# Two pairs of normalisations run as one stream each, and the experts' inputs are masked on GpSimd

## The chip, the cores and the metric

One core of one Trainium2 chip. The metric is the device time of one execution in microseconds (us), the median of several runs.

## The reference

A vision and text model in one kernel: patch embedding of four 224x224 images, two window-attention blocks, a small recurrent text encoder, a selective state-space layer (Mamba) over the joined sequence, and a mixture of experts. What the change touches is the normalisation, which stands in many places, and the last layer:

```python
def _layer_norm(x, g, b, eps=1e-05):
    m = jnp.mean(x, -1, keepdims=True)
    v = jnp.mean((x - m) ** 2, -1, keepdims=True)
    return (x - m) / jnp.sqrt(v + eps) * g + b

def _L0_ffn_ref(x, Wg, bg, W1, b1, W2, b2):
    B, S, D, E, H, K = (4, 1024, 64, 8, 128, 2)
    gate_scores = x @ Wg + bg
    _, idx = jax.lax.top_k(gate_scores, K)
    mask = jax.nn.one_hot(idx, E, dtype=x.dtype).sum(axis=-2)
    xf = x.reshape(-1, Dv)
    mf = mask.reshape(-1, E)
    h = jax.nn.gelu(jnp.einsum('td,edh->teh', xf, W1) + b1[None], approximate=False)
    y = jnp.einsum('teh,ehd->ted', h, W2) + b2[None]
    out = jnp.einsum('ted,te->td', y, mf)
    return out.reshape(Bv, Sv, Dv)
...
h = h + _L0_attn_ref(_layernorm(h), ...)
h = h + _L0_ffn_ref(_layernorm(h), ...)
```

Every expert's result counts for a token only where the expert is one of the token's two best by score. The layer runs on 4 x 3168 tokens of 64 channels.

## The kernel before, in words

The state lies in two tiles x and y of 128 partitions by 6336 columns: 64 channels of two batches on each half of the partitions. All stages go over it in 16 chunks (NCH) of 396 columns (CH). Each stage is a block: the engines start it together and meet at its end, and within it they are ordered by counting semaphores and by the order written out for each engine.

**A normalisation** (`crossed_norm`, L97) is one such block. Per chunk TensorE subtracts the mean (centre, L156) into one of six PSUM buffers (UX) and, three chunks later (LAG), forms the variance from the squares (L161). The squares come from ScalarE (L194) for every third chunk, else from a copy on VectorE (L179) and a multiplication on GpSimd (L213). ScalarE takes Ln and Exp (L199, L204), VectorE scales (L174), and GpSimd applies gain and offset (L221). Where the result is added into another tile (`plus`), ScalarE squares all chunks, VectorE applies gain and offset (L184) and GpSimd adds (L218). A chunk's centre product waits until the chunk six back is scaled (L147), and on ScalarE the Exp of chunk c-4 stands behind the square of chunk c and the Ln of chunk c-3. In the opening, the normalisation after the patch embedding (y to x, L1749) is followed directly by the first one of the first window block (x to y, L1751). At the end, the one that closes the state-space layer (`plus=x`, L1772) is followed by one small block that makes two constant matrices for the experts (L1779, L1780), and by the last normalisation, without gain (x to y, L1782).

**The experts** (`experts`, L1509) are the last block. The head of a chunk (L1560): a score product on TensorE (L1563), its copy to SBUF with the bias on ScalarE (L1629), a product that forms all pairwise differences (L1568), the comparisons on VectorE (L1648, L1651), a product that counts for each expert how many beat it (L1571), and from that rank two masks on VectorE: `left`, 1 where the expert is left out (L1657), and `pick`, 1 where it is chosen (L1658). Then for each of 8 experts the up-projection (L1581: two products of 64 rows, one for each half), a small bf16 product with `left` (L1584) that adds -2^40 for left-out tokens, so that GELU gives 0, GELU on ScalarE (L1636) and, two experts later, the down-projection (L1596), summed in PSUM over the experts. A product of `pick` with b2 opens the sum (L1593). VectorE adds the sum to x (L1677), TensorE transposes it (L1604), VectorE copies it out (L1664), and SP's queue stores it (L1685). TensorE's order is a written one: up(c, ex), down of two experts before, the head's parts for chunk c+1 after experts 1, 3 and 5, and the transposes of chunk c-1 after expert 4. The weights come in one transfer (L1769) ahead of the feed-forward `mlp` (L226), whose up-projection (L251) and down-projection (L263) have the experts' shapes.

The state-space layer before it also uses DRAM to spread rows over partitions: SP writes them (L1156), waits (L1161) and reads them back spread (L1161, L1166).

Of the kernel before, what the change touches and what calls it, by code (L numbers as in the profile page):

```python
# [17 lines left out]
P = 128  # L18
# [25 lines left out]
OUT_OF_REACH = -float(2 ** 40)  # L44
# [4 lines left out]
def peeled(eng, n, body):  # L49
# [17 lines left out]
    "me_score me_score_out me_diff me_tied me_beats me_rank me_picked me_up me_gelu me_each me_masked "  # L67
    "me_biased me_down me_added st_turned st_turned_out st_written0 st_written1 "
# [28 lines left out]
def crossed_norm(core, src, dst, gamma=None, beta=None, plus=None):  # L97
# [7 lines left out]
    UX, UV, LAG = 6, 2, 3  # L105
    k = core.count_pass("crossed")
    B = k * NCH
    BN = core.passes.get("cn_normed", 0) * NCH
    BA = core.passes.get("cn_added", 0) * NCH
    affine = gamma is not None  # L110

    def by_scalar(c):
        return plus is not None or c % 3 == 0

    scalar_before, pool_before = core.squares
    scalar_squares = [scalar_before + sum(by_scalar(i) for i in range(c + 1)) for c in range(NCH)]
    pool_squares = [pool_before + sum(not by_scalar(i) for i in range(c + 1)) for c in range(NCH)]
    core.squares = scalar_squares[-1], pool_squares[-1]
    if affine:
        core.count_pass("cn_normed")  # L120
    if plus is not None:
        core.count_pass("cn_added")
# [5 lines left out]
    with ExitStack() as ctx:  # L128
# [4 lines left out]
        sc = core.sb(ctx, f"cn{k}_sc", [P, U, CH]) if affine else None  # L133
        out = core.sb(ctx, f"cn{k}_out", [P, U, CH]) if plus is not None else None
# [6 lines left out]
        with nc.Block() as block:  # L141
            @block.tensor
            def _(pe):
                for c in range(NCH + LAG):
                    v = c - LAG
                    if c < NCH:
                        pe.wait_ge(scaled, CREDIT + B + c + 1 - UX)  # L147
                    if v >= 0:
                        if by_scalar(v):
                            pe.wait_ge(scalar_squared, CREDIT + scalar_squares[v])  # L150
                        else:
                            pe.wait_ge(pool_squared, CREDIT + pool_squares[v])
                        pe.wait_ge(logged, CREDIT + B + v + 1 - UV)
                    for half in range(2):
                        if c < NCH:
                            m = pe.matmul(xc[halves[1 - half], c % UX, :CH], core.centre[halves[half], :],  # L156
                                          src[halves[half], c * CH:(c + 1) * CH], start=True, stop=True)
                            if half:
                                m.then_inc(centre_mm, 1)
# [7 lines left out]
            def _(dve):  # L167
                for c in range(NCH + 6):
                    v = c - 5
                    if 0 <= v < NCH:  # L170
                        dve.wait_ge(rstd, CREDIT + B + v + 1)
                        if affine:
                            dve.wait_ge(normed, CREDIT + BN + v + 1 - U)
                        dve.tensor_tensor(sc[:, v % U, :] if affine else cols(dst, v), xc[:, v % UX, :CH],  # L174
                                          rs[:, v % U, :], ALU.mult).then_inc(scaled, 1)
                    if c < NCH and not by_scalar(c):
                        dve.wait_ge(centre_mm, CREDIT + B + c + 1)
                        dve.wait_ge(pool_squared, CREDIT + pool_squares[c] - (U - 1))
                        dve.tensor_copy(xs[:, (pool_squares[c] - 1) % U, :], xc[:, c % UX, :CH]).then_inc(copied, 1)  # L179
                    v = c - 6  # L180
                    if plus is not None and 0 <= v < NCH:
                        dve.wait_ge(scaled, CREDIT + B + v + 1)
                        dve.wait_ge(added, CREDIT + BA + v + 1 - U)
                        dve.tensor_scalar(out[:, v % U, :], sc[:, v % U, :], gamma, beta, ALU.mult,  # L184
# [3 lines left out]
            def _(act):  # L188
                act.preload_act_table_set(LN_EXP)
                for c in range(NCH + 4):  # L190
                    if c < NCH and by_scalar(c):
                        act.wait_ge(centre_mm, CREDIT + B + c + 1)
                        act.wait_ge(var_mm, CREDIT + B + c + 1 - U)
                        act.activation(sq[:, c % U, :], xc[:, c % UX, :CH], ACT.Square).then_inc(scalar_squared, 1)  # L194
                    v = c - 3
                    if 0 <= v < NCH:
# [3 lines left out]
                    v = c - 4  # L200
# [6 lines left out]
            def _(pool):  # L207
                for c in range(NCH + 5):
                    if c < NCH and not by_scalar(c):
                        xs_c = xs[:, (pool_squares[c] - 1) % U, :]  # L210
                        pool.wait_ge(copied, CREDIT + pool_squares[c])
                        pool.wait_ge(var_mm, CREDIT + B + c + 1 - U)
                        pool.tensor_tensor(sq[:, c % U, :], xs_c, xs_c, ALU.mult).then_inc(pool_squared, 1)  # L213
                    v = c - 5
                    if affine and v >= 0:
                        if plus is not None:
# [1743 lines left out]
```

## Time and profile before

| | us |
|---|---|
| median of 3 runs (lowest, highest) | 2030.83 (2030.12, 2031.13) |
| the profiled execution's own time | 2027.31 |
| its span, first to last instruction | 2025.5 |
| granted TensorE clock, mean over the span | 0.86 |
| busy in the span: PE | 1657.3 |
| busy in the span: ScalarE (ACT), VectorE (DVE), GpSimd (POOL) | 1358.4, 1350.7, 1163.7 |

The profile is of one execution. Times in a timeline are from the start of the span. PE is TensorE's matmul, PEld its weight loads, DVE VectorE, ACT ScalarE, POOL GpSimd, SPq the DMA issues of SP. A row of a timeline can merge several instructions (x4); an f32 product is recorded as two instructions. Busy time of matmuls overlaps, as they are pipelined, so what one costs is read from the distance between starts. "<-" in brackets names what ended the idle time before.

### The profile page before, as it was taken

The numbers are of one execution on the slowest core, as the hardware profiler recorded it, in microseconds if no ns is written. First come the engines' busy times: TensorE is split into PE (matmuls) and PEld (weight loads), VectorE is DVE, ScalarE is ACT, GpSimd is POOL, SyncE is SP. The second block draws the span as 40 slices with busy tenths as digits, with TensorE's granted clock in tenths as the row PEclk, the third lists the DMA queues.
The fourth block names the chain that finished last, engine by engine and source line by source line (L and its number), as shares of the span: only waits on it lengthen the run. The fifth ranks groups of instructions, "written<-read, shape, count | busy, mean of one in ns | idle before, by whom it ended". The sixth has DMA issues, their size and how long they took to land. (4 is left out here: it accounts for less than half of the span.)

```text
span 2025.5 us, 43463 instructions
## 1 busy us (share of the span) xinstructions
PE 1657.3 (82%) x15300; PEld 658.1 (32%) x15300; DVE 1350.7 (67%) x1920; ACT 1358.4 (67%) x2705; POOL 1163.7 (57%) x1334
## 2 busy tenths in 40 slices
PE   6699997868999969867777777667775695899999
PEld 2255554215555522312222222122221221233333
DVE  4588885237888832689999999999999315112111
ACT  6588886665888865876676777666763677454554
POOL 4756663245667540589999999999998404000000
PEclk9899998998999989977677667766665898899999
DMA  2000000000000000455665566556652000000000
GB/s 76 4 6 8 6 5 2 1 3 2 8 5 8 3 1 0 100 128 122 138 137 116 122 137 136 117 122 138 136 117 57 21 0 1 5 13 13 9 13 17
DMA packets 58825, 103.97 MB, mean 51 GB/s; under 512 B 18496, under 2 KB 37504, under 8 KB 58496
## 3 DMA queue, kind: packets, MB, share of 16 engines
q1 hardware_dynamic: 58624, 101.32, 22.1%
q8 instruction: 123, 2.02, 0.4%
q14 instruction: 78, 0.64, 0.1%
HBM read 84.26 MB, written 17.03 MB: 50 GB/s over the span
## 5 line engine op out<-in xcount | busy, mean ns | idle before, releaser
L1450 POOL TENSOR_TENSOR mb_hc<-mb_hst,mb_crep 128x396 f32<-128x396 f32 x512 | 516.2, 1026 | 40.5 <-DVE mb_hst L1406 35.5
L1406 DVE TENSOR_TENSOR_SCAN mb_hst<-mb_da,mb_carry,mb_dr 128x396 f32<-128x396 f32 x448 | 472.0, 1054 | 0.0
L1270 ACT ACTIVATE mb_da<-mb_rep,a_t 128x396 f32<-128x396 f32 x512 | 304.7, 619 | 153.5 <-DVE mb_hst L1406 146.5
L1392 DVE TENSOR_TENSOR mb_dr<-mb_rep,mb_brep 128x396 f32<-128x396 f32 x512 | 294.2, 575 | 5.8 <-issue 5.8
L1220 PE MATMUL mb_ysum<-mb_hc,pack_mamba 128*32 128x396 f32 x1024 | 161.1, 713 | 109.8 <-POOL mb_hc L1450 109.3
L1636 ACT ACTIVATE me_hid<-me_ps,pack_moe 128x396 f32<-128x396 f32 x256 | 137.3, 587 | 141.1 <-PE me_ps L1584 141.1
L463 POOL TENSOR_TENSOR at_km<-at_kf,pack_base 128x784 f32<-128x784 f32 x128 | 192.6, 1516 | 44.0 <-ACT at_kf L708 42.7
L1208 PE MATMUL mb_brep<-mb_bc,pack_mamba 32*128 32x396 f32 x256 | 157.4, 704 | 30.6 <-DVE mb_dr L1392 30.0
L870 DVE TENSOR_TENSOR at_scores<-at_scores,bias 128x784 f32<-128x784 f32 x128 | 125.5, 981 | 78.5 <-PE at_scores L558 76.0
L738 ACT ACTIVATE at_pt<-at_tp 98x512 f32<-98x512 f32 x256 | 137.6, 589 | 28.4 <-PE at_tp L570 28.3
L882 DVE TENSOR_TENSOR at_e<-at_scores,at_mx 128x784 f32<-128x784 f32 x128 | 124.8, 975 | 10.1
L213 POOL TENSOR_TENSOR cn_sq<-cn_xs 128x396 f32<-128x396 f32 x70 | 59.3, 847 | 123.0 <-DVE cn_xs L179 122.9
L878 DVE TENSOR_REDUCE at_mx<-at_scores 128x16 f32<-128x784 f32 x128 | 124.3, 971 | 3.6
L1581 PE MATMUL me_ps<-y,pack_moe 64*128 64x396 f32 x512 | 121.5, 552 | 1.1 <-DVE me_pick L1658 1.1
L161 PE MATMUL cn_var<-cn_sq,pack_base 64*64 64x396 f32 x512 | 116.5, 533 | 3.5 <-ACT cn_lg L199 3.4
L558 PE MATMUL at_scores<-at_km,at_qf 64*64 64x392 f32 x1024 | 116.1, 526 | 3.1 <-DVE at_e L882 3.1
L1596 PE MATMUL me_ps<-me_hid,pack_moe 128*64 128x396 f32 x512 | 113.0, 521 | 0.0
L156 PE MATMUL cn_xc<-x,pack_base 64*64 64x396 f32 x320 | 75.6, 572 | 44.5 <-DVE cn_sc L174 18.9
L732 ACT ACTIVATE at_e<-at_e 128x784 f32<-128x784 f32 x128 | 110.9, 867 | 0.0
L174 DVE TENSOR_TENSOR cn_sc<-cn_xc,cn_rs 128x396 f32<-128x396 f32 x112 | 63.2, 569 | 54.8 <-ACT cn_rs L204 48.5
L1208 PEld LDWEIGHTS mb_brep<-mb_bc,pack_mamba 32*128 32x128 f32 x256 | 48.7, 236 | 148.9 <-issue 140.8
L1220 PEld LDWEIGHTS mb_ysum<-mb_hc,pack_mamba 128*32 128x32 f32 x1024 | 23.2, 125 | 223.3 <-POOL mb_hc L1450 217.4
(196 smaller groups left out, 3143.4 us busy)
## 6 DMA issues: line engine op xcount, KB each, us to landing
mb_rep<-dt_rows SPq DMA_DIRECT2D x128, 396.0 KB, 6.4
mb_crep<-c_rows SPq DMA_DIRECT2D x128, 198.0 KB, 8.4
dt_rows<-mb_dtu SPq DMA_DIRECT2D x32, 396.0 KB, 2.4
out_dram<-me_tok SPq DMA_DIRECT2D x32, 99.0 KB
tx_w<-txt_w_dram SPq DMA_DIRECT2D x12, 129.0 KB, 2.1
pack_swin<-swin_dram SPq DMA_DIRECT2D x2, 649.5 KB, 5.6
pack_mamba<-mamba_dram SPq DMA_DIRECT2D x1, 1040.5 KB, 8.3
pack_moe<-moe_dram SPq DMA_DIRECT2D x1, 977.0 KB, 4.6
```

The lines of the kernel that those rows point to most:

```text
L463: pool.tensor_tensor(km[:, j, 2 * q:2 * q + 2, :].rearrange("p w (h m) -> p w h m", m=WN), kf[:, j, 2 * q * WN:(2 * q + 2) * WN].rearrange ...
L738: act.activation(pt[:, 0:8 * P].rearrange("p (w t n) -> p w t n", w=2, t=2)[:, :, part, :], tp[0:2 * WN, part, :].rearrange("p (w n) -> p ...
L870: dve.tensor_tensor(sc, sc, p["bias"][:, kind:kind + 2, :], ALU.add).then_inc(biased, 1)
L878: dve.tensor_reduce(mx[:, q % 2, :].rearrange("p (w h) -> p w h", w=2), by_head, AX.X, ALU.max).then_inc(maxed, 1)
L882: dve.tensor_tensor(e[:, q].rearrange("p w (h m) -> p w h m", m=WN), by_head, mx[:, q % 2, :].rearrange("p (w h) -> p w h", w=2).unsqueeze ...
L1208: pe.matmul(brep[g4 % 2][:, :CH], p["sel_b"][:, nq, :], bc[:, k % BCB, :], start=True, stop=True).then_inc(b_mm, 1)
L1220: m = pe.matmul(ysum[32 * q:32 * q + 32, :CH], p["fold"], hc[:, (4 * g4 + q) % HCB, :], start=False, stop=(g4 % 4 == 3))
L1270: act.activation(da[:, g % DAB, :], rep[:, k % 2, w % 4, 0, :], ACT.Exp, scale=p["A"][:, w:w + 1]).then_inc(decay, 1)
L1392: dve.tensor_tensor(dr[g % DRB][:, :CH], rep[:, k % 2, w % 4, 1, :], brep[g4 % 2][:, :CH], ALU.mult).then_inc(driven, 1)
L1406: dve.tensor_tensor_scan(hst[:, g % HSB, :], da[:, g % DAB, :], dr[g % DRB][:, :CH], before, ALU.mult, ALU.add).then_inc(scanned, 1)
L1450: pool.tensor_tensor(hc[:, g % HCB, :], hst[:, g % HSB, :], crep[:, k % 2, w // 4, :], ALU.mult).then_inc(hc_done, 1)
L1636: act.activation(hid[:, ex % 4, half, :], ps[UP[ex % 2][half]][:, :CH], ACT.Gelu, bias=p["b1"][:, ex:ex + 1]).then_inc(gelued, 1)
```

## The change

`crossed_norms` takes one or two normalisations. With two it goes over 32 items: the chunks of the first, and from the sixth on, after each of them, the chunk of the second that lies five behind (AHEAD). Buffers and lags count items. The centre product of a chunk of the second waits until the first has finished that chunk. Used for the opening pair and for the last pair; the block for the constant matrix (one now) stands ahead of the last pair.

In the experts, `left`, its product and its constant are gone. `pick` is written to DRAM by SP's queue and read back spread over the 64 partitions of each half, for all 8 experts (`fetch_mask`, two chunks ahead), and GpSimd multiplies the input by it, expert by expert, up to four ahead (`xm`). As a masked-out token now yields GELU(b1) in place of 0, that leak is computed once ahead and taken off through b2 and a closing constant (`leaks`, `closing`). The score product and its copy are folded into the pairs product (`fold`, `w_diff`). The heads run two chunks ahead.

```diff
-def crossed_norm(core, src, dst, gamma=None, beta=None, plus=None):
+def crossed_norms(core, *norms):
...
+    AHEAD = 5
...
+        for c in range(NCH + AHEAD):
+            if c < NCH:
+                items.append((norms[0], c))
+            if c >= AHEAD:
+                items.append((norms[1], c - AHEAD))
...
-                    if c < NCH:
-                        pe.wait_ge(scaled, CREDIT + B + c + 1 - UX)
+                    if i < N:
+                        norm, c = items[i]
+                        pe.wait_ge(scaled, CREDIT + B + i + 1 - UX)
+                        if norm is not norms[0]:
+                            first = items.index((norms[0], c))
+                            if norms[0].plus is not None:
+                                pe.wait_ge(added, CREDIT + added_by[first])
+                            else:
+                                pe.wait_ge(normed, CREDIT + normed_by[first])
...
@@ experts: TensorE
-                def head(c, stage):
-                    if stage == 0:
-                        pe.wait_ge(picked, CREDIT + 2 * c)
-                        pe.matmul(ps[0][0:2 * NE, :CH], p["wg"], xn[:, c * CH:(c + 1) * CH], start=True,
-                                  stop=True).then_inc(score_mm, 1)
...
+                def fold():
+                    pe.matmul(ps[0][:, :P], p["wg_rows"], p["pairs"], start=True, stop=True)
+                    pe.matmul(ps[1][:, 0:1], p["pairs"], p["bg"], start=True, stop=True).then_inc(folded, 1)
...
+                def differences(c):
+                    pe.wait_ge(ready, CREDIT + 1)
+                    pe.wait_ge(beats, CREDIT + c)
+                    pe.matmul(ps[0][:, :CH], w_diff[:, :], xn[:, c * CH:(c + 1) * CH], start=True,
+                              stop=True).then_inc(diff_mm, 1)
...
                 def up(c, ex):
+                    g = c * NE + ex
+                    pe.wait_ge(masked, CREDIT + g + 1)
+                    pe.wait_ge(gelued, CREDIT + 2 * (g + 1 - 2))
+                    for half in range(2):
+                        m = pe.matmul(ps[UP[ex % 2][half]][:, :CH], p["w1"][halves[half], ex, :],
+                                      xm[halves[half], g % XB, :], start=True, stop=True)
+                    m.then_inc(up_mm, 1)
...
-                    for half in range(2):
-                        m = pe.matmul(ps[UP[ex % 2][half]][:, :CH], core.left_of[halves[half], ex, :],
-                                      left[halves[half], c % 2, :], start=False, stop=True)
-                    m.then_inc(up_mm, 1)
...
+                fold()
+                differences(0)
+                ranks(0)
+                differences(1)
+                leaks()
+                ranks(1)
...
-                    if ex in HEAD_AT and c + 1 < NCH:
-                        head(c + 1, HEAD_AT.index(ex))
+                    if ex == DIFF_AT and c + 2 < NCH:
+                        differences(c + 2)
+                    if ex == RANK_AT and c + 2 < NCH:
+                        ranks(c + 2)
...
+            @block.gpsimd
+            def _(pool):
+                for c in range(NCH):
+                    pool.wait_ge(got[c % 2], 32 * (c // 2 + 1))
+                    for ex in range(NE):
+                        g = c * NE + ex
+                        pool.wait_ge(up_mm, CREDIT + g + 1 - XB)
+                        pool.tensor_tensor(xm[:, g % XB, :], xn[:, c * CH:(c + 1) * CH], spread[:, c % 2, ex, :],
+                                           ALU.mult).then_inc(masked, 1)
...
@@ experts: VectorE
-                        dve.tensor_scalar(left[:, j, :], ps[0][:, :CH], 2.0, None, ALU.is_ge).then_inc(picked, 1)
...
+                    dve.tensor_scalar(pick[:, c % 3, :], ps[1][:, :CH], 2.0, None, ALU.is_lt).then_inc(picked, 1)
...
+                    if c + 2 < NCH:
+                        compare(c + 2)
                     if c > 0:
                         turned_copy(c - 1)
...
+                    if c + 2 < NCH:
+                        choose(c + 2)
+                    dve.wait_ge(ready, CREDIT + 3)
                     dve.wait_ge(down_mm, CREDIT + (c + 1) * NE)
...
@@ experts: SP
+                def fetch_mask(c):
+                    par, turn = c % 2, c // 2
+                    sp.wait_ge(picked, CREDIT + c + 1)
+                    if turn > 0:
+                        sp.wait_ge(got[par], 32 * turn)
+                    for half in range(2):
+                        sp.dma_start(pick_dram[par][NE * half:NE * half + NE, :],
+                                     pick[C * half:C * half + NE, c % 3, :]).then_inc(put[par], 16)
+                    sp.wait_ge(put[par], 32 * (turn + 1))
+                    sp.wait_ge(masked, CREDIT + NE * (c - 1))
+                    for half in range(2):
+                        sp.dma_start(spread[halves[half], par],
+                                     pick_dram[par].rearrange("(h e) c -> h e c", h=2)[half:half + 1]
+                                     .to_broadcast([C, NE, CH])).then_inc(got[par], 16)
...
+                fetch_mask(0)
+                fetch_mask(1)
+                for c in range(NCH):
+                    if c > 0:
+                        store(c - 1)
+                    if c + 2 < NCH:
+                        fetch_mask(c + 2)
+                store(NCH - 1)
...
@@ build
-            crossed_norm(core, y, x, g["pe_g"], g["pe_nb"])
             for i, (sw, _, _) in enumerate(swins):
-                crossed_norm(core, x, y, sw["g1"], sw["n1"])
+                into_swin = Norm(x, y, sw["g1"], sw["n1"])
+                if i == 0:
+                    crossed_norms(core, Norm(y, x, g["pe_g"], g["pe_nb"]), into_swin)
...
-            crossed_norm(core, y, y, p["ln2_g"], p["ln2_b"], plus=x)
...
-            crossed_norm(core, x, y)
+            crossed_norms(core, Norm(y, y, p["ln2_g"], p["ln2_b"], plus=x), Norm(x, y))
```

## Rows read from the trace of the kernel before

**Rows 1.** The page, chain that ended last: share of the span by engine.

```profile
PE 14%; DVE 0%; issue 0%; ACT 0%; ACTq 0%
```

**Rows 2.** Windows: stretch, length; busy PE, PEld, DVE, ACT, POOL; PEclk, DMA share, GB/s.

```profile
1723.50:1741.40 17.90, 14.36 (x47) 4.60 (x49) 2.76 (x5) 6.70 (x11) 0.00 (x0) 0.71 0.00 1
1851.65:1869.82 18.17, 18.17 (x93) 6.06 (x92) 3.51 (x6) 9.16 (x17) 0.00 (x0) 1.00 0.05 12
```

**Rows 3.** Timeline of a steady experts chunk: start us, us, engine, line, op, tiles.

```profile
1861.17 0.84 PE L1563 MATMUL me_ps<-y,pack_moe 128*16 128x396 f32 x2
...
1861.94 0.94 PE L1581 MATMUL me_ps<-y,pack_moe 64*128 64x396 f32 x4
...
1862.71 0.34 PE L1584 MATMUL me_ps<-me_left,left_of 64*128 64x396 bf16 x2
...
1862.97 0.93 PE L1593 MATMUL me_ps<-me_pick,pack_moe 128*128 128x396 f32 x2
1863.16 1.07 ACT L1636 ACTIVATE me_hid<-me_ps,pack_moe 128x396 f32<-128x396 f32 x2 [0.53 <-PE me_ps L1584]
...
1863.83 0.89 PE L1596 MATMUL me_ps<-me_hid,pack_moe 128*64 128x396 f32 x4
...
1864.65 0.94 PE L1581 MATMUL me_ps<-y,pack_moe 64*128 64x396 f32 x4
```

**Rows 4.** Timeline of VectorE: scalings of the opening pair, then the last pair.

```profile
25.30 0.57 DVE L174 TENSOR_TENSOR cn_sc<-cn_xc,cn_rs 128x396 f32<-128x396 f32 x1 [0.56 <-ACT cn_rs L204]
...
40.59 0.57 DVE L174 TENSOR_TENSOR cn_sc<-cn_xc,cn_rs 128x396 f32<-128x396 f32 x1 [0.73 <-ACT cn_rs L204]
...
43.30 1.05 DVE L174 TENSOR_TENSOR cn_sc<-cn_xc,cn_rs 128x396 f32<-128x396 f32 x2 [0.33 <-ACT cn_rs L204]
...
70.19 1.05 DVE L174 TENSOR_TENSOR cn_sc<-cn_xc,cn_rs 128x396 f32<-128x396 f32 x2 [0.33 <-ACT cn_rs L204]
...
1670.62 0.57 DVE L174 TENSOR_TENSOR cn_sc<-cn_xc,cn_rs 128x396 f32<-128x396 f32 x1 [5.54 <-ACT cn_rs L204]
...
1685.66 0.57 DVE L174 TENSOR_TENSOR cn_sc<-cn_xc,cn_rs 128x396 f32<-128x396 f32 x1 [0.71 <-ACT cn_rs L204]
...
1722.13 1.05 DVE L174 TENSOR_TENSOR y<-cn_xc,cn_rs 128x396 f32<-128x396 f32 x2 [0.33 <-ACT cn_rs L204]
```

**Rows 5.** Timeline of TensorE in the feed-forward before the last pair.

```profile
1647.08 0.94 PE L251 MATMUL mlp_up<-y,pack_mamba 64*128 64x396 f32 x4
1647.95 0.89 PE L263 MATMUL mlp_down<-mlp_hid,pack_mamba 128*64 128x396 f32 x4
```

**Rows 6.** Timeline of GpSimd in both pairs, and VectorE between the last two.

```profile
27.26 1.33 POOL L221 TENSOR_SCALAR x<-cn_sc,pack_base 128x396 f32<-128x396 f32 x2
...
1672.96 1.02 POOL L218 TENSOR_TENSOR x<-x,cn_out 128x396 f32<-128x396 f32 x1 [67.49 <-DVE cn_out L184]
...
1693.32 2.17 POOL L218 TENSOR_TENSOR x<-x,cn_out 128x396 f32<-128x396 f32 x2 [0.30 <-DVE cn_out L184]
...
1695.83 0.23 DVE L1779 CAST rank_all<-pack_moe 128x128 bf16<-128x128 f32 x1 [2.19 <-PEq L141]
```

**Rows 7.** DMA issues, the tile mb_rep, and SP's wait (total, times, longest).

```profile
mb_rep<-dt_rows SPq DMA_DIRECT2D x128, 396.0 KB, 6.4
...
pack_moe<-moe_dram SPq DMA_DIRECT2D x1, 977.0 KB, 4.6
...
L1161 SPq DMA_DIRECT2D mb_rep<-dt_rows x128: 302/425/664, 835.0 to 1525.6; - x128
...
DMA to landing us min/median/max: 3.8/6.4/8.9
...
SPq L1161 <- DMA dt_rows<-mb_dtu: 43.3, 32, 3.8
```

**Rows 8.** Timeline where the first experts chunk starts.

```profile
1729.34 0.56 DVE L1658 TENSOR_SCALAR me_pick<-me_ps 128x396 f32<-128x396 f32 x1
...
1729.95 1.69 PE L1581 MATMUL me_ps<-y,pack_moe 64*128 64x396 f32 x4 [1.14 <-DVE me_pick L1658]
```

More of the change, by code:

```diff
@@ L105, in crossed_norm, with running, by_scalar, on_scalar @@
     UX, UV, LAG = 6, 2, 3
+    AHEAD = 5
     k = core.count_pass("crossed")
[L107 to L122, printed above, removed]
+    if len(norms) == 1:
+        items = [(norms[0], c) for c in range(NCH)]
+    else:
+        items = []
+        for c in range(NCH + AHEAD):
[3 more added lines that the diff above has]
+                items.append((norms[1], c - AHEAD))
+    N = len(items)
+    B, squared_by_scalar, squared_by_pool, BN, BA = core.norm_counts
+    def running(first, chosen):
+        return [first + sum(chosen(*items[j]) for j in range(i + 1)) for i in range(N)]
+    def by_scalar(norm, c):
+        return norm.plus is not None or c % 3 == 0
+    def on_scalar(i):
+        return by_scalar(*items[i])
+    scalar_squares = running(squared_by_scalar, by_scalar)
+    pool_squares = running(squared_by_pool, lambda norm, c: not by_scalar(norm, c))
+    normed_by = running(BN, lambda norm, c: norm.affine)
+    added_by = running(BA, lambda norm, c: norm.plus is not None)
+    core.norm_counts = B + N, scalar_squares[-1], pool_squares[-1], normed_by[-1], added_by[-1]
     s = core.sem
@@ L132, in crossed_norm @@
         rs = core.sb(ctx, f"cn{k}_rs", [P, U, CH])
-        sc = core.sb(ctx, f"cn{k}_sc", [P, U, CH]) if affine else None
-        out = core.sb(ctx, f"cn{k}_out", [P, U, CH]) if plus is not None else None
+        sc = core.sb(ctx, f"cn{k}_sc", [P, U, CH])
+        out = core.sb(ctx, f"cn{k}_out", [P, U, CH])
         xc = core.ps(ctx, f"cn{k}_xc", [P, UX, 512])
@@ L1541, in at @@
             return t[:, bass.ds(c * CH, CH)]
-        def chunks(eng, head, units):
-            for stage in range(3):
-                head(0, 0, stage)
-            def pair(i):
-                for j in range(2):
-                    c = i * 2 + j
-                    units(c, j, lambda stage: head(c + 1, 1 - j, stage) if not (isinstance(c, int) and c == NCH - 1)
-                          else None)
-            with eng.Fori(0, NCH // 2 - 1) as i:
-                pair(i)
-            pair(NCH // 2 - 1)
         with nc.Block() as block:
@@ L1696, in build @@
         core.closed_before = 0
-        core.squares = 0, 0
+        core.norm_counts = 0, 0, 0, 0, 0
         def group(ctx, name):
@@ L1902, in _layout @@
     b2[:NE, C:], b2[C:C + NE, :C] = f["b2"], f["b2"]
-    left = z((P, NE), np.float32)
-    for half in range(2):
-        left[C * half + np.arange(NE), np.arange(NE)] = np.float32(OUT_OF_REACH)
     pairs = z((2 * NE, 2, NE, NE), np.float32)
```

226 lines of the change are left out of this document (122 added, 104 removed).

## The prediction

> **What bounds the kernel now.** The change touches two pieces: two pairs of normalisations, and the experts at the end. I read the chain of waits first. Its last part lies on TensorE and runs through the matmuls of the experts [rows 1], so what TensorE does there is path. The windows by stage show how: in a steady chunk of 18.17 us TensorE is busy for all 18.17 at a granted clock of 1.00, ScalarE for 9.16, VectorE for 3.51, GpSimd for none; only the first 17.9 us stand at 0.71, with TensorE partly idle [rows 2]. The timeline of a chunk gives the price of each product, as the distance from its start to the next start [rows 3]: score 0.77 us, up-projection 0.77, product with left 0.26, bias 0.86, down-projection 0.82. Eight experts at 0.77 + 0.26 + 0.82 = 1.85 make 14.8, and score, bias and pairs (128 columns out, as the bias: 0.86) bring 17.3 of the 18.17; the ranking and the four transposes are the rest. GELU takes 1.07 per expert [rows 3], so ScalarE has slack.
>
> The normalisations are not bound by an engine but by a loop: a slot on TensorE waits for the scaled result six items back, its variance goes through ScalarE, and VectorE scales. The starts of that scaling give the pace. In the opening it is (40.59 - 25.30)/11 = 1.39 us per item, and (43.78 - 40.59)/4 = 0.80 for the last four, once no squares are left (43.78 is the second of the two in the row at 43.30); both opening normalisations together take from 25.30 to 70.67. Where all squares are on ScalarE (the one that adds into x) it is (1685.66 - 1670.62)/10 = 1.50, since the square stands in ScalarE's queue ahead of the Exp that frees the next slot; that normalisation and the last one together take from 1670.62 to 1722.61 [rows 4].
>
> **Experts, steady part.** The product with left goes. It does not save its 0.26: an up-projection that is followed directly by a down-projection costs 0.87 until the down starts, as the feed-forward before shows [rows 5], against 0.77 + 0.26 = 1.03 now. So an expert goes from 1.85 to 0.87 + 0.82 = 1.69, and 128 of them save 128 x 0.16 = 20.5 us. The score product goes: 15 in the stream x 0.77 = 11.5. One pairs product more (for the second chunk) moves ahead of the stream: 0.9. Together 32.9 us, and a chunk takes 18.17 - 8 x 0.16 - 0.77 = 16.1. The score's copy on ScalarE (16) and the left comparison on VectorE (16) go too and are worth nothing, as neither engine is the bound; the sum with a scalar in its place costs what the plain sum costs.
>
> GpSimd gets 128 multiplications of 128x396 with two inputs. The nearest row is its addition into x, 1.02 us [rows 6]; that is under 1.69, it works up to four experts ahead, and eight take 8.2 of 16.1 us. Taken as hidden. Without that cover each one over 1.69 would cost its excess 128 times.
>
> The mask now travels: VectorE's pick, two small writes to DRAM, then two reads that spread it to 792 KB each, 1584 KB per chunk. The same bytes move now in four of the issues of mb_rep, which take 0.425 us each to issue and land 6.4 after it (median, longest 8.9), so 7.7 to 10.2 from the first issue to the last landing; the expert weights, 977 KB in 4.6, would make 7.5 [rows 7]. I take 8.5 from first issue to landing, range 7.5 to 10.2. Waits of SP for the write of the time steps are 1.35 us on average and 3.8 at most [rows 7]; I take 2.1 for the small write, 3 where an output store is in front of it. By the Trainium skill (DMA: Bandwidth & Descriptors, Anatomy of one DMA) a transfer costs about 2.0 us plus its bytes at 436 GB/s, which is 5.7 us for the spread; by that the sum would be 2.8 us lower than mine. The rows of mb_rep are slower than that, so I keep theirs.
>
> Does it keep up? Take chunk c as starting at 0. Rank and choice for c+2 stand behind the transposes and the copy of c-1 in VectorE's order, and the SP queue issues the store of c-1 first. Six experts, bias and pairs give 6 x 1.69 + 0.86 + 0.86 + 0.3 = 12.2; transposes, copy and choice bring 14.1, store and write 18.2, the spread 26.7. Chunk c+2 starts at 32.2 and needs its first product 1.1 before, so the spread has 4.4 us to spare. GpSimd loses one expert of its four ahead, TensorE nothing. Queued behind SP's new waits are only the next store, which VectorE needs two chunks later.
>
> **Experts, start.** Now the first up-projection starts at 1729.95, 0.04 after the pick ends [rows 8]. Afterwards the fold takes the place of the score and its copy (about 0.5 shorter, an estimate: two narrow products and a 128-column copy against a full product and a full copy) and the left comparison ahead of the pick goes (0.5), so the pick is there at about 1728.9. Then come issue and write 2.7, spread 8.5, one multiplication 1.1: 1741.2. That is 11.3 us later, fully exposed, since nothing else is left to do: the products for the second chunk and for the leaks (what a zero input still yields through the bias, some 64 small records) fit into it. TensorE ramps up from the low clock in both cases (now the first up takes 1.69 instead of 0.94 [rows 3, 8]), so that is no term. Experts: 32.9 - 11.3 = **21.6 us less**.
>
> **Opening pair.** A second normalisation inside the first's stream keeps the loop's pace, for a third of each kind is squared on ScalarE as now: 31 distances, 27 x 1.39 + 4 x 0.80 = 40.7. The fill, drain, table load and block switch between them go. But the first item of the second waits until GpSimd has finished chunk 0: its pair of affine instructions starts at 27.26 [rows 6], so 27.9, against a slot at 25.9 when the first scaling ends: 2.1 later. 45.4 - 40.7 - 2.1 = **2.6 us less**.
>
> **Last pair.** The first kind has all squares on ScalarE and sits at every other position, so it holds the whole stream at 1.50: 27 x 1.50 + 4 x 0.80 = 43.7. Its first chunk is in x only at 1673.98 [rows 6], 2.8 after the slot (its first scaling ends at 1671.2); the next two pay serially through scaling, affine step and addition, 2.0 more by the same steps. The copy of the rank matrix and its block move ahead of the pair (0.23, plus 0.34 since GpSimd's end at 1695.49 [rows 6]): 0.6, exposed there. 52.0 - 43.7 - 4.8 - 0.6 = **2.9 us less**. For each pair the bounds are 4 us worse (four pool squares in a row, with affine steps of 0.67 each, then set the pace) and 4 us better (no start delay).
>
> **Sum.** 21.6 + 2.6 + 2.9 = 27.1 us. The profiled execution took 2027.31 (span 2025.5), which becomes 2000.2; the median of the runs, 2030.83, lies 3.5 above it, so I forecast 2003.7.
>
> **Rivals.** *The spread sets the pace (other side).* In the steady part two chunks take 19.3 us plus the spread, so from 12.9 us per spread TensorE waits, and each further us costs 14/2 = 7 us plus 1 at the start. From about 15.7 us on (gains 27.1 - 4.4 = 22.7 used up at 8 per us) the kernel is slower. At 17 us, as if only half of the DMA engines carried it, it is 27.1 - 4.4 - 33 = -10: 2041. For it: 64 partitions read one and the same row of 12.7 KB, which no row shows. Against: mb_rep moves those bytes in 10.2 at worst. Chance 0.10.
>
> *The merged streams give nothing back.* The start waits and the slower kind take all that the boundary cost, the exposed start is 3 us longer: 27.1 - 5.5 - 3 = 18.6, so 2012. For: the pace is latency, not work. Chance 0.2.
>
> *The streams gain more.* If the start waits hide and the mixed stream runs at 1.39, the last pair gains 27 x 0.11 + 4.8 more and the opening 2.1: 37, so 1994. For: no engine is full. Against: the parity argument above. Chance 0.1.
>
> *GpSimd is the bound.* It would need 2.0 us per multiplication (16.1/8). VectorE is busy 3.5 of 18 us here, and even the addition beside a busy VectorE took 1.02. At 2.3 us a chunk would take 18.4, with the start a loss of about 10: 2041. Chance 0.03. The Trainium skill (GPSIMD Engine Reference, When to use GPSIMD) puts two-input elementwise work on VectorE, as GpSimd is about twice as slow; the rows agree on that (1.02 against the 0.57 of a scaling [rows 4, 6]), and here it is bought with an idle engine.
>
> That the change does not do what it says would show as a left-over product or a boundary between the merged norms; the code leaves no room for either (0.01).
>
> **Numbers.** The forecast's own case has 0.56. About 4 us, 0.2%, is what a measurement of this kernel can tell from no change. Range 1990 to 2020: from the better streams, a spread of 7.5 us and a chain ahead of it 2 to 3 us shorter, to streams that give nothing with the start 5 us longer and a pace of 16.5. Faster 0.83 (forecast, both stream cases but for their tails), same 0.06, slower 0.11.
>
> **What the profile after would show.** Right: in a steady chunk 1.69 per expert and 16.1 us per chunk, TensorE full at clock 1.00; the first up-projection about 18 us after the experts' first product; GpSimd at 1.0 us per multiplication; merged streams of 43 us (opening) and 49 us (last), first to last scaling. Wrong: TensorE idle ahead of up-projections with GpSimd waiting for the spread, an expert at 1.59 or 1.85, a gap between first scalings of over 3 us at a stream's head, or a landing above 12.9 us.

## The result, and the profile after

| | before | after |
|---|---|---|
| median, lowest to highest (5 runs each, on the same chip) | 2030.83, 2030.07 to 2031.13 | 2020.3, 2013.58 to 2024.6 |
| the profiled execution, its span | 2027.31, 2025.5 | 2020.3, 2018.5 |
| mean granted clock of the profiled execution | 0.860 | 0.843 |

The ratio is 0.9944, with a 95% interval of 0.9921 to 0.9967: faster by 10.5 us, where 27.1 were forecast, and 0.3 us above the upper end of the range. In the profiled execution the gain is 7.0 us, so 20.1 are missing. ScalarE loads a table of functions where a stage begins, and the distances between these loads divide the span:

| stage (us) | before | after | change | forecast |
|---|---|---|---|---|
| opening pair | 53.9 | 55.9 | +2.0 | -2.6 |
| everything between the pairs, untouched | 1592.9 | 1598.2 | +5.3 | 0 |
| last pair | 58.1 | 65.8 | +7.7 | -2.9 |
| experts | 302.1 | 279.9 | -22.2 | -21.6 |

One block changed sides of a boundary: the copy of the constant matrix lay inside the last pair before and lies ahead of its table load now. From the start of the feed-forward's last addition to that load it is 0.85 us before and 1.40 after. So 0.5 of the 5.3 are this block, for which the forecast of the last pair had put 0.6, and the last pair itself lost 8.2.

**The experts are as forecast.** These are the windows of after: the experts' start, and a chunk in the steady stretch (columns as in [rows 2]).

```profile
1738.60:1757.30 18.70, 9.67 (x76) 7.04 (x76) 5.21 (x13) 1.47 (x2) 1.10 (x2) 0.59 0.41 90
1786.80:1802.80 16.00, 16.00 (x75) 5.15 (x73) 3.05 (x6) 8.57 (x16) 8.14 (x8) 1.00 0.53 117
```

TensorE is again full for the whole chunk at clock 1.00, while GpSimd, idle in [rows 2], works half of it. The timeline of after shows the next chunk from inside, with the queue of SP in it.

```profile
1803.71 0.94 PE L1615 MATMUL me_ps<-me_xm,pack_moe 64*128 64x396 f32 x4
1803.75 0.69 SPq L1739 DMA_DIRECT2D c_rows<-me_pick  x2
...
1804.57 0.89 PE L1627 MATMUL me_ps<-me_hid,pack_moe 128*64 128x396 f32 x4
...
1804.74 1.03 POOL L1665 TENSOR_TENSOR me_xm<-y,me_spread 128x396 f32<-128x396 f32 x1 [0.66 <-PE me_ps L1615]
...
1805.39 0.94 PE L1615 MATMUL me_ps<-me_xm,pack_moe 64*128 64x396 f32 x4
1805.70 1.09 SPq L1744 DMA_DIRECT2D me_spread<-c_rows  x2
```

Up to down 0.86, down to up 0.82: an expert takes 1.68 us, where the three products of [rows 3] took 1.85. The stores of two neighbouring chunks are 16.1 us apart (18.17 before). The start, against [rows 8], is this:

```profile
1743.74 0.57 DVE L1694 TENSOR_SCALAR me_pick<-me_ps 128x396 f32<-128x396 f32 x1
...
1744.33 0.67 SPq L1739 DMA_DIRECT2D c_rows<-me_pick  x2
1746.10 1.09 SPq L1744 DMA_DIRECT2D me_spread<-c_rows  x2
...
1756.20 5.90 POOL L1665 TENSOR_TENSOR me_xm<-y,me_spread 128x396 f32<-128x396 f32 x6 [25.25 <-DMA me_spread<-c_rows]
1756.33 1.09 SPq L1744 DMA_DIRECT2D me_spread<-c_rows  x2
1757.27 0.50 PEld L1615 LDWEIGHTS me_ps<-me_xm,pack_moe 64*128 64x128 f32 x4 [7.36 <-POOL me_xm L1665]
```

From the end of the pick (1744.30) to the first up-projection (1757.27) are 13.0 us, of which 10.1 from the first issue of the spread to GpSimd's first multiplication. The first up-projection stands 18.7 us behind the table load.

**The merged streams are what fell short.** TensorE's waits of after in the last pair, by whom it waited for (total us, times, longest):

```profile
PE cn_xc L181 <- POOL x L249: 10.4, 5, 3.7
PE cn_xc L181 <- DVE cn_sc L201: 5.0, 6, 1.2
PE cn_xc L181 <- issue: 3.3, 1, 3.3
```

and TensorE's timeline there, head and tail:

```profile
1683.23 0.51 PE L181 MATMUL cn_xc<-x,pack_base 64*64 64x396 f32 x1 [3.74 <-POOL x L249]
...
1684.05 0.86 PE L181 MATMUL cn_xc<-y,pack_base 64*64 64x396 f32 x1
...
1687.97 0.89 PE L181 MATMUL cn_xc<-x,pack_base 64*64 64x396 f32 x1 [2.30 <-POOL x L249]
...
1691.78 0.89 PE L181 MATMUL cn_xc<-x,pack_base 64*64 64x396 f32 x1 [0.89 <-POOL x L249]
...
1726.17 0.89 PE L181 MATMUL cn_xc<-x,pack_base 64*64 64x396 f32 x1 [2.21 <-POOL x L249]
...
1731.05 0.89 PE L181 MATMUL cn_xc<-x,pack_base 64*64 64x396 f32 x1 [3.29 <-issue]
```

The rows with x as input from 1683 to 1692 are the first three chunks of the second normalisation, each waiting for the addition into x. The prediction has them. The last two are chunks 14 and 15, and the prediction does not have them. The one marked "issue" waits for the same thing: its addition is the row of GpSimd here, which ends at 1730.95. The rows of VectorE ahead of it show what came first: the scaling of that chunk, a copy for chunk 14 of the second normalisation, the scaling of the next item, and only then the affine step of the chunk.

```profile
1725.09 0.57 DVE L201 TENSOR_TENSOR cn_sc<-cn_xc,cn_rs 128x396 f32<-128x396 f32 x1
1727.81 0.57 DVE L208 COPY cn_xs<-cn_xc 128x396 f32<-128x396 f32 x1 [2.15 <-PE cn_xc L181]
1728.89 0.57 DVE L203 TENSOR_TENSOR y<-cn_xc,cn_rs 128x396 f32<-128x396 f32 x1 [0.52 <-ACT cn_rs L234]
1729.38 0.48 DVE L214 TENSOR_SCALAR cn_out<-cn_sc,pack_mamba 128x396 f32<-128x396 f32 x1
...
1729.93 1.02 POOL L249 TENSOR_TENSOR x<-x,cn_out 128x396 f32<-128x396 f32 x1 [0.64 <-DVE cn_out L214]
```

The reason is in the order of items: in the middle, the centre products of one chunk in the two normalisations lie 11 items apart, but with AHEAD = 5 only 6 at the head and, once the first normalisation has no chunks left to put in between, 10, 9, 8, 7 and 6 at the tail. Six is the distance at which a slot must already wait for the scaling; everything behind the scaling comes on top. In the last pair that is more than the affine step and the addition themselves: VectorE's written order puts the affine step behind that copy and that scaling, so from the chunk's own scaling at 1725.09 to the end of its addition it took 5.9 us. The opening has the same two waits, as TensorE's timeline shows. The second is put down to VectorE's scaling, which had ended at 65.57; the operation that it waited for is GpSimd's, which ends at 66.44.

```profile
28.04 0.63 PE L181 MATMUL cn_xc<-x,pack_base 64*64 64x396 f32 x1 [2.99 <-POOL x L253]
...
65.77 0.67 POOL L253 TENSOR_SCALAR x<-cn_sc,pack_base 128x396 f32<-128x396 f32 x1
...
66.54 0.89 PE L181 MATMUL cn_xc<-x,pack_base 64*64 64x396 f32 x1 [2.68 <-DVE cn_sc L201]
```

These rows show something else: the same product takes 0.49 to 0.54 us at the high level of the clock (2.4 GHz), and 0.86 to 0.92 behind most of the waits, at the low one (1.2 GHz). The windows of both streams by halves, after:

```profile
1672.80:1705.00 32.20, 23.18 (x132) 6.80 (x132) 12.73 (x25) 20.13 (x41) 11.08 (x12) 0.62 0.00 1
1705.00:1738.60 33.60, 18.46 (x132) 4.47 (x125) 17.82 (x34) 21.54 (x47) 13.72 (x15) 0.80 0.00 1
18.60:46.00 27.40, 18.89 (x136) 5.40 (x136) 13.03 (x25) 17.59 (x35) 16.14 (x22) 0.88 0.01 1
46.00:74.60 28.60, 16.14 (x124) 3.94 (x124) 14.95 (x28) 19.96 (x43) 21.48 (x31) 0.94 0.00 1
```

and before, the last pair and the first half of the opening:

```profile
1665.40:1696.90 31.50, 15.92 (x128) 4.75 (x128) 17.86 (x34) 22.83 (x49) 16.50 (x16) 0.91 0.00 1
1696.90:1723.50 26.60, 18.21 (x128) 5.38 (x129) 14.09 (x26) 19.18 (x40) 8.47 (x10) 0.91 0.00 1
18.60:46.00 27.40, 18.16 (x130) 5.29 (x132) 14.09 (x26) 19.52 (x40) 18.95 (x26) 1.00 0.00 1
```

The granted clock of the last pair fell from 0.91 to 0.62 and 0.80: much of the stream ran at 1.2 GHz. At the head the products turned long within 0.8 us of the end of the 3.74 us wait (0.51 at 1683.23, 0.86 at 1684.05), and the wait of 2.30 found them long already; behind the waits of 2.21 and 3.29 at the tail they are long from the first one on. As the loop is a chain through all engines, longer products lengthen each round. VectorE's scalings of after, one item of each kind between these two rows:

```profile
1692.37 0.57 DVE L201 TENSOR_TENSOR cn_sc<-cn_xc,cn_rs 128x396 f32<-128x396 f32 x1 [0.47 <-ACT cn_rs L234]
...
1696.17 0.57 DVE L201 TENSOR_TENSOR cn_sc<-cn_xc,cn_rs 128x396 f32<-128x396 f32 x1 [0.46 <-ACT cn_rs L234]
```

3.8 us for two items, against the forecast's 2 x 1.50. From first to last scaling the opening stream took 47.5 us (forecast 43) and the last 58.0 (forecast 49). The last pair lost 1.7 us more ahead of its first scaling, which came 6.95 us behind the table load, against 5.26 before: its first products ran at the low level, 0.86 us each.

### The profile page after: what moved, and what is told of

The parts are those of the page before. It is cut to its first block and busy times, and to the rows that moved or that the text cites. A ratio compares the mean times of both kernels' runs of the same rounds, so it can differ in the third digit from the quotient of the medians.

```text
span 2018.5 us, 43383 instructions
## 1 busy us (share of the span) xinstructions
PE 1650.3 (82%) x15080; PEld 652.3 (32%) x15080; DVE 1344.4 (67%) x1910; ACT 1346.5 (67%) x2688; POOL 1293.1 (64%) x1462
## 5 line engine op out<-in xcount | busy, mean ns | idle before, releaser
L1438 DVE TENSOR_TENSOR_SCAN mb_hst<-mb_da,mb_carry,mb_dr 128x396 f32<-128x396 f32 x448 | 457.2, 1021 | 0.0
L1424 DVE TENSOR_TENSOR mb_dr<-mb_rep,mb_brep 128x396 f32<-128x396 f32 x512 | 279.5, 546 | 5.3 <-issue 5.3
L1665 POOL TENSOR_TENSOR me_xm<-y,me_spread 128x396 f32<-128x396 f32 x128 | 130.5, 1024 | 143.6 <-PE me_ps L1615 94.0
L914 DVE TENSOR_TENSOR at_e<-at_scores,at_mx 128x784 f32<-128x784 f32 x128 | 124.8, 975 | 10.8 <-DVE at_mx L910 1.2
L186 PE MATMUL cn_var<-cn_sq,pack_base 64*64 64x396 f32 x512 | 128.8, 591 | 1.8 <-ACT cn_lg L229 1.7
L1615 PE MATMUL me_ps<-me_xm,pack_moe 64*128 64x396 f32 x512 | 121.1, 551 | 7.1 <-POOL me_xm L1665 7.1
L181 PE MATMUL cn_xc<-x,pack_base 64*64 64x396 f32 x320 | 80.7, 593 | 52.4 <-DVE cn_sc L201 26.2
```

Of the source, the lines that this page charges most:

```text
L1424: dve.tensor_tensor(dr[g % DRB][:, :CH], rep[:, k % 2, w % 4, 1, :], brep[g4 % 2][:, :CH], ALU.mult).then_inc(driven, 1)
L1438: dve.tensor_tensor_scan(hst[:, g % HSB, :], da[:, g % DAB, :], dr[g % DRB][:, :CH], before, ALU.mult, ALU.add).then_inc(scanned, 1)
L1615: m = pe.matmul(ps[UP[ex % 2][half]][:, :CH], p["w1"][halves[half], ex, :], xm[halves[half], g % XB, :], start=True, stop=True)
L1665: pool.tensor_tensor(xm[:, g % XB, :], xn[:, c * CH:(c + 1) * CH], spread[:, c % 2, ex, :], ALU.mult).then_inc(masked, 1)
```

## The experiments

Nine kernels, each timed against the kernel before on its chip, whose median there was 2029.7 to 2030.2. "Scalings" is the time from the first to the last scaling of the pair. All are after with one edit, or with the edit named.

| kernel | median us | ratio, 95% | opening scalings | last scalings | experts |
|---|---|---|---|---|---|
| after | 2020.3 | 0.9944, 0.9921 to 0.9967 | 47.5 | 58.0 | 279.9 |
| e1 four normalisations apart | 2006.81 | 0.9891, 0.9877 to 0.9905 | 46.2 | 51.2 | 278.9 |
| e2 last two apart | 2009.52 | 0.9908, 0.9892 to 0.9925 | 47.2 | 50.3 | 278.7 |
| e3 AHEAD = 8 | 1995.6 | 0.9832, 0.9819 to 0.9844 | 40.8 | 43.0 | 278.7 |
| e4 filled waits | 2012.71 | 0.9925, 0.9909 to 0.9941 | 45.4 | 53.4 | 278.7 |
| g1 early first spread | 2000.12 | 0.9855, 0.9841 to 0.9869 | 40.8 | 43.0 | 277.9 |
| g2 AHEAD = 11 | 1993.29 | 0.9833, 0.9818 to 0.9849 | 40.8 | 42.5 | 278.4 |
| g3 head 5, tail 8 | 2004.76 | 0.9881, 0.9864 to 0.9899 | 43.6 | 50.0 | 280.0 |
| g4 spread twice | 2046.31 | 1.0074, 1.0059 to 1.0089 | 40.8 | 43.0 | 331.0 |
| g5 AHEAD = 6 | 2004.67 | 0.9882, 0.9862 to 0.9902 | 42.3 | 49.1 | 278.5 |

**e1 and e2: the streams undone.** With the new experts kept, both pairs run apart again, or only the last.

```diff
-            crossed_norms(core, Norm(y, y, p["ln2_g"], p["ln2_b"], plus=x), Norm(x, y))
+            crossed_norms(core, Norm(y, y, p["ln2_g"], p["ln2_b"], plus=x))
+            crossed_norms(core, Norm(x, y))
```

> The experts of after, with all four normalisations in blocks of their own again (the matrix copy stays ahead of the last two). Theory 1, the streams lose what the experts gain: opening pair back from 55.9 to 53.9 us (18.7 to the next table load), last pair from 65.8 to about 58, experts unchanged at 279-280, so about 2008 to 2010 us, and the spread between runs falls back to about 1 us. Rival, the untouched stages are slower because of the new experts or the changed layout: it stays 4 to 5 us above that, 2013 to 2015.

> As e1_both_apart, but the opening pair runs as one stream. Theory 1: the opening stream costs 2 us against two blocks, so e1 + 2, and what the untouched stages drift comes with it (up to 4 more). Rival, the stream of two kinds alike is a gain and only the last one loses: e1 - 2 to - 3.

The experts alone bring 2006.81, some 23 us below before, about what was forecast for them. Merging both pairs then costs 13.5 us by the medians (2020.3 - 2006.81), of which the last pair has 10.8 (2020.3 - 2009.52). In the profiled executions the last pair, from its table load to the next stage, takes 65.8 us merged and 59.0 in e2. For the opening alone the cost isn't clear of the noise: the intervals of e1 and e2 overlap, and it takes 55.9 us in after, 56.5 in e2, and 55.5 with two blocks in e1, where 53.9 were expected as before (granted clock in the two blocks 0.97 and 0.91, against 1.00 and 0.94).

**e3, g5, g2: the distance.** One number is changed, AHEAD from 5 to 8, to 6 and to 11.

```diff
-    AHEAD = 5
+    AHEAD = 8
```

> After, with the second normalisation eight chunks behind in place of five, so that a chunk's centre product comes at least 9 items after that of the first, at the head and at the tail (6 now). Theory 1 (the waits at head and tail, and the low clock they leave behind, are the loss): no wait of TensorE over 1.2 us in the streams, last stream (first to last scaling) 47 to 50 us in place of 58, opening 43 to 44 in place of 48, total 2003 to 2008. Rival (a mixed stream is slow in itself, by its loop): streams within 1.5 us of 58 and 48, total 2017 to 2022.

> The second normalisation six chunks behind instead of five, nothing else: its first and last centre products stand 7 items behind those of the first, not 6. By the theory that the missing distance at head and tail is the loss, one item more gives back one slot of wait at each end of each stream and part of the low clock that follows from them: last stream 49 to 54 us from first to last scaling (58.0 at five, 43.0 at eight), opening 43 to 46 (47.5 and 40.8), time 2004 to 2014. By the rival that eight chunks helped because buffers and engines fall into another order, with nothing to do with the distance, six would stand with five: 2018 or more, or with eight: 1998 or less.

> After, with the second normalisation eleven chunks behind (at least 12 items between the two centre products). Theory 1 (nine items cover the path through scaling, affine step, addition): no further gain, within 1.5 us of e3, 1994 to 1997. Rival (more room still helps): the streams 2 or more us shorter than e3's 50.8 and 49.6 from block to block, 1990 to 1993.

With 8, the streams take 40.8 and 43.0 us. That is better than expected (43 to 44 and 47 to 50), as is the time, 1995.6 for 2003 to 2008. The prediction's two pace terms, without its start waits, are 40.7 and 43.7. TensorE's waits of e3 in the last pair, and its windows there:

```profile
PE cn_xc L181 <- DVE cn_sc L201: 10.6, 15, 1.2
PE cn_xc L181 <- DVE y L203: 3.2, 7, 0.7
```

```profile
1667.60:1693.00 25.40, 16.88 (x132) 5.13 (x132) 13.00 (x25) 20.91 (x44) 11.75 (x12) 0.93 0.00 1
1693.00:1718.40 25.40, 14.97 (x124) 3.72 (x124) 18.15 (x34) 20.44 (x44) 13.02 (x15) 1.00 0.01 2
```

No wait for GpSimd's addition is left, the longest within the stream is 1.2 us, and the clock stands at 0.93 and 1.00. One chunk more of distance (g5) already gives 5.2 us of the opening's 6.7 and 8.9 of the last stream's 15.0; beyond 8 there is little left (g2: nothing, and 0.5), and the intervals of e3 and g2 lie on each other. From block to block the last pair of g2 is 2.2 us shorter than that of e3 (48.6 for 50.8), but 1.7 of it stand ahead of the first scaling (5.25 us behind the table load for 6.95). The opening of g5 came out a little better than expected (42.3 for 43 to 46), the last stream and the time as expected. More distance costs nothing that shows: the longer head and tail of single items is paid back by the waits that go.

**e4: the clock apart from the waits.** In the slots that wait, TensorE first works through products whose result nobody reads; the waits stay.

```diff
+                            fill = {0: 13, 1: 6, 14: 6, 15: 11} if norms[0].plus is not None else {0: 9, 15: 8}
+                            for _ in range(fill.get(c, 0)):
+                                pe.matmul(xc[C:2 * C, i % UX, CH:512], core.ones64[0:C, 0:C], core.filler[0:C, 0:512 - CH],
+                                          start=True, stop=True)
```

> After, with products that nobody reads put into the waits for the first normalisation's chunk (19 at the head and 17 at the tail of the last stream, 9 and 8 in the opening), so that TensorE is busy in them. The order and all real waits stay. Theory 2 (the clock that falls during the waits is most of the loss): granted clock in the first half of the last pair from 0.62 to over 0.9, the stream from 58 to 51-53 us, total 2012 to 2015. Theory 3 (the waits themselves are the loss, the clock hardly matters): stream 57 to 59, total 2018 to 2023.

The windows of e4 in the last pair, and in the first half of the opening:

```profile
1667.90:1700.00 32.10, 23.83 (x178) 10.04 (x178) 14.32 (x27) 21.96 (x46) 12.65 (x13) 0.84 0.00 1
1700.00:1728.90 28.90, 17.59 (x150) 6.91 (x151) 16.40 (x32) 19.32 (x43) 12.14 (x13) 1.00 0.01 1
18.60:46.00 27.40, 19.97 (x158) 7.31 (x158) 13.41 (x25) 17.96 (x36) 16.54 (x23) 1.00 0.00 1
```

The clock rose from 0.62 and 0.80 to 0.84 and 1.00 in the last pair, in its first half not to the expected 0.9, and from 0.88 to 1.00 in the opening's first half. The last stream shrank by 4.6 us, the opening by 2.1, in one execution of each kernel. The median is 7.6 us below that of after, as expected, with added work; but the two intervals overlap, and single runs of each lie 11 us apart, so the whole time alone doesn't prove a gain. By the traces, of the 15.0 us that the last stream is longer than with AHEAD = 8, at least 4.6 are the low clock and up to 10.4 the waits (the filling brought no full clock in the first half); in the opening 2.1 and 4.6.

**g3: head against tail.** Five chunks behind for the first three chunks, then eight, so that only the head waits.

```diff
+            if a == NCH or a - b > (AHEAD if b < 3 else 8):
+                items.append((norms[1], b))
+                b += 1
```

> After's order at the head (first three chunks of the second normalisation five behind), eight behind from the fourth chunk on, so that the tail has nine items of room. Theory 1 says head and tail each have their waits: last pair between e3's 50.8 and after's 65.8, about 57, with the waits at the head (3.7 and 2.3 us idle on TensorE) left and those at the tail (2.2 and 3.3) gone; opening about 51.5; total 2002 to 2007. If the head alone and the clock that it takes down did all of it, the last pair stays over 62.

The last stream takes 50.0: 8.0 less than after, so that much came from the tail, and the other 7.0 down to 43.0 from the head, the low clock that follows each included. In the opening it is 3.9 for the tail and 2.8 for the head. From block to block the last pair took 56.1 us, the opening 52.5, and the time is 2004.76, all near what was expected. TensorE's waits for GpSimd's addition in the last pair of g3 are the head's three alone:

```profile
PE cn_xc L184 <- POOL x L252: 7.5, 3, 3.8
```

**g4: the spread's room.** e3, with the mask read a second time into a tile that nothing uses, and GpSimd waiting for both copies.

```diff
+                    for half in range(2):
+                        sp.dma_start(spare[halves[half], par],
...
-                        pool.wait_ge(got[c % 2], 32 * (c // 2 + 1))
+                        pool.wait_ge(got[c % 2], 64 * (c // 2 + 1))
```

> e3_ahead8, with every spread read twice (the second copy into a tile that nobody reads), 3168 KB per chunk. By the predicted bound (two chunks take 19.3 us plus the spread; from 12.9 us per spread TensorE waits): the spread takes 15 to 17 us, a chunk (17.2 to 18.2)/1 instead of 16.1, so 15 to 29 us in the steady part and 7 to 8 at the start, total 2018 to 2032. If the transfer had far more room than that (it overlaps better than I reckon), under 8 us in all.

The start grew by 7.4 us, as expected, but the experts by 52.3 in all, and the time went to 2046.31, above the expected 2032. These lines of g4 are the landings of the second copy (from its own issue), GpSimd's wait for it and SP's wait for the small write in the stretch behind the start, and the rate of the DMA queues there.

```profile
DMA to landing us min/median/max: 12.5/14.5/16.7
```

```profile
POOL me_xm L1666 <- DMA me_spare<-c_rows: 104.6, 13, 10.2
```

```profile
SPq L1745 <- DMA c_rows<-me_pick: 37.3, 14, 4.2
```

```profile
GB/s 158 214 164 187 218 131 218 218 98 213 209 115 218 218 129 218 219 123 211 219 146 218 187 91 213 216 158 207 187 129 216 196 171 203 181 171 211 168 188 216
```

Where the reads fill a slice, the rate stands at 216 to 219 GB/s and goes no higher (single slices of e3 read up to 234). Twice 1584 KB is 3.24 MB, 14.9 us at that rate, and every chunk needs it. Added to it is the small write, which SP waits for 2.7 us on average (1.2 at most in e3), and its issue. The stores of chunks come 18.9 us apart on average (264.8 over 14), 16.1 to 22.3 each, against 15.9 (222.6 over 14) in e3. So a spread of that length does set the pace and makes the kernel slower than before: the mechanism of the prediction's other side is real. But its price per us was too low. The account that fits these rows is that it took two chunks' time for one spread, where each chunk has a spread of its own that goes over the same queue.

**g1: the exposed start.** e3, with the first spread split so that experts 0 and 1 have their masks first.

```diff
+                    parts = [(early, 0, EARLY), (got[par], EARLY, NE)] if c == 0 else [(got[par], 0, NE)]
```

> e3_ahead8, with the first chunk's spread in two parts: experts 0 and 1 first (396 KB) and the other six behind, so that GpSimd can mask two experts early. Theory (the 11.7 us that the experts start later are the write and the whole spread of 1584 KB, 8.5 of them the spread): the first up-projection starts 4 to 6 us earlier, the total falls by 3 to 5 us against e3, 1991 to 1993; less than the full 6 because experts 2 and on may wait for the rest. Rival (most of it is fixed cost per transfer): under 2 us.

The first up-projection comes 13.0 us behind the table load instead of 18.2, as expected, yet the experts end only 0.8 us sooner. The expected 3 to 5 us are not there: the median, 2000.12, is above that of e3. TensorE's timeline of g1 shows where it went.

```profile
1726.66 3.01 PE L1616 MATMUL me_ps<-me_xm,pack_moe 64*128 64x396 f32 x8 [0.49 <-POOL me_xm L1671]
1729.60 1.58 PE L1603 MATMUL me_ps<-y,me_w_diff 128*128 128x396 f32 x2
1733.57 0.96 PE L1616 MATMUL me_ps<-me_xm,pack_moe 64*128 64x396 f32 x4 [2.39 <-POOL me_xm L1671]
1734.46 1.69 PE L1625 MATMUL me_ps<-me_pick,pack_moe 128*128 128x396 f32 x2
1736.08 1.59 PE L1628 MATMUL me_ps<-me_hid,pack_moe 128*64 128x396 f32 x4
```

Two experts and a product of the head run early, but at 1.2 GHz for the most part (granted clock 0.62 from 1722 to 1736), and then TensorE waits for the rest of the mask. The third up-projection is 2.3 us earlier than in e3 (19.9 against 22.2 behind the table load), the fourth 0.8. What bounds the start is when the whole mask is there.

**The best version.** e3 and g2 beat both kernels, by 25 and 27 us of median against the one in the change: 1995.6 and 1993.29.

## Why the prediction was wrong

Of the 20.1 us missing in the profiled execution, the last pair has 10.6, the opening 4.6 and the stages between, put at nothing, 5.3 (0.5 of it the moved block); the experts gave back 0.6.

- **Experts, steady: right.** 1.68 us per expert (forecast 1.69), 16.1 us per chunk, GpSimd at 1.02 each and hidden. GpSimd waited for the mask in 13 chunks behind the start (24 us in all), and TensorE stayed full (16.00 of 16.00 us).
- **Experts, start: right but for 0.9 us.** 18.7 us to the first up-projection, against 6.5 before: 12.2 later, where 11.3 were forecast. The rest of the experts saved 34.4 instead of 32.9, so that the sum came out 0.6 better than forecast. The write took 1.8 from issue to the first issue of the spread, which leaves 10.1 until GpSimd began, at the long end of the range for a spread; the halves landed 6.1 to 10.8 us (median 8.2) after their issues. In g4 the queues filled with such reads moved about 218 GB/s; at that rate the 1584 KB take 7.4 of the 10.1 us, an estimate. By the Trainium skill (DMA: Bandwidth & Descriptors, Anatomy of one DMA), about 2.0 us plus the bytes at 436 GB/s would have made 5.7, an estimate by a fit for transfers that GpSimd issues, while SP issues these. The trace speaks against it for reads that spread rows, as did those of mb_rep in [rows 7].
- **Pace terms of the streams: right.** 40.7 and 43.7 for the pace alone; 40.8 and 43.0 with AHEAD = 8. The argument that the kind with all its squares on ScalarE holds the whole stream at 1.50 stands nearly: in e3 the mixed stretch of the last stream, 13 items from 1688.19 to 1707.10, runs at 1.45 each, and the first kind alone ahead of it at 1.50.
- **The step that failed is the waits of the merged streams.** It charged the second normalisation's *first* chunks only, 2.1 us in the opening and 4.8 in the last pair, and let the last four items run at 0.80. The same shortage stands at the tail: g3 puts it at 3.9 and 8.0 us. The head was under-sized too: 2.8 and 7.0. Together 6.7 where 2.1 stood, and 15.0 where 4.8 stood. A sign of being wrong that the prediction named was there too, a gap of over 3 us between scalings at a stream's head: 4.6 in the opening (26.27 to 30.89) and 4.8 in the last stream (1681.06 to 1685.81). The prediction's bound of "4 us worse" for each pair came from GpSimd's squares, another mechanism, and did not cover this.
- **The step that was missing altogether is the clock.** [Rows 2] and [rows 8] showed that TensorE comes to a start at the low level, but the prediction took the level of the clock in the streams as given. e4 prices it at 4.6 us at least in the last stream and 2.1 in the opening; it is part of the 15.0 and 6.7.
- The rival "the merged streams give nothing back" had the direction and the place, but its worst was a stream as long as before. They were longer: from first to last scaling by 2.1 and 6.0 us.
- **What stays open.** The untouched stages took 5.3 us more in the profiled execution of after, 4.8 without the moved block; among the experiments they went from 1593.6 (e1) to 1599.3 (e3), without regard to the edit. Most of it lies in two feed-forwards, at a lower granted clock: the last one took 59.6 us at 0.97 before and 62.0 at 0.94 after, the moved block's 0.5 included, and these are the windows of the other, before and after:

```profile
748.40:805.90 57.50, 55.13 (x256) 16.55 (x256) 10.28 (x17) 35.49 (x65) 0.00 (x0) 0.97 0.00 1
```

```profile
750.50:809.90 59.40, 56.48 (x256) 16.85 (x257) 10.27 (x17) 35.49 (x66) 0.00 (x0) 0.94 0.00 1
```

  Why the clock was lower there, no run shows. Nor is it settled why the runs of after lie 11 us apart, where those of before, beside it, lay within 1.1. They follow the mean granted clock: 2013.58 at 0.853, 2016.09 at 0.851, 2020.3 at 0.843, 2021.91 at 0.841, 2024.6 at 0.838. Without a merged pair (e1) the runs lie within 1.9 us, but with AHEAD = 8 within 5.2 and with 11 within 10.1, so the waits alone don't explain it. What decides the clock of a run was not tried.

## What to carry to other kernels

When one pass is laid into another some steps behind, count the distance between a producer and its consumer in slots at *both* ends of the stream, not only in its middle: it is shortest where one of the two has no items, and must cover the whole latency up to the last operation that the consumer needs, with whatever each engine's written order puts in front of it. A wait of a few us on TensorE in a loop that is bound by latency had a second price here, the clock afterwards; filling the wait with unread products tells the two apart, as far as the filling brings the clock back. And a transfer that each step needs is to be set against one step's time, however many buffers it has.

## What was not expected of the hardware

- Unread products in TensorE's waits made both streams shorter, by 2.1 and 4.6 us, with the clock of the last pair at 0.84 and 1.00 for 0.62 and 0.80 (medians 2012.71 against 2020.3 us, with overlapping intervals).
- Reads that spread one row over 64 partitions moved about 218 GB/s where they filled the queues (g4). The short write of 12.4 KB behind such reads was waited for up to 4.8 us, against 1.2 in the steady chunks of e3. This is SP's wait in the experts of after (total, times, longest):

```profile
SPq L1744 <- DMA c_rows<-me_pick: 22.1, 16, 4.8
```
